# First attention of a fused decoder: the four late query projections one to a round in rounds 0 to 3

## The chip, the core and the metric

The kernel runs on one core of a Trainium2 chip. The metric is the device time of one launch in microseconds (us).

## What is computed

A decoder of two layers with the normalisation after each block. `x` is (4, 1024, 512) in float32: 4 batches, 1024 tokens, width 512. Each batch goes through six blocks:

```
x = layernorm(x + attention_A(x))       # 16 heads of 32, causal mask within the first 512 keys
x = layernorm(x + cross_attention_B(x, ctx))
x = layernorm(x + lora_experts_C(x))
x = layernorm(x + flow_attention_D(x))
x = layernorm(x + cross_attention_E(x, ctx))
x = layernorm(x + bitlinear_ffn_F(x))   # 512 -> 2048, depthwise conv, silu, 2048 -> 512
```

The change lies in attention A, the first attention:

```
q, k, v = x Wq^T, x Wk^T, x Wv^T              # 16 heads of 32
for each window of 512 queries:
    scores = q k^T / sqrt(32)
    scores = where(triu(1), -max, scores)     # the query's place in its window against the key's place
    out    = softmax(scores) v
A = out Wo^T
```

By the mask no query sees keys beyond the first 512, in either window, and within them only those up to its own place in the window.

## The kernel before, in words

All five engines walk one list of steps, which `schedule(b)` writes out for each of the four batches; every engine does its share of a step when it comes to it, and semaphores order the rest. Nothing else decides the order: TensorE's instruction stream, say, is exactly the steps that have TensorE work, in the list's order.

Projections. The queries of attention A are eight tiles of 128 x 512 (128 features, that is four heads, by a window of 512 tokens): tile n is feature group n // 2 and window n % 2. Each takes four matmuls of 128 x 512 in float32 on TensorE (`project`, L372), which the trace shows as eight records, and one evacuation from PSUM by ScalarE (L823). Tiles 0 to 3 are made ahead of the attention, those of batches 1 to 3 within the last block of the batch before. Tiles 4 to 7, the late ones, go into the attention itself (step `a_query` in `schedule`, L152 and L153) and are written to `a_q_late`.

Rounds. The attention's 2 windows x 16 heads x 4 query tiles of 128 are cut into 20 groups (`GROUPS`): one round for each, for four heads at a time, with one or two query tiles to a group, and two rounds at the end that only finish. In round i TensorE gets, in this order:

- the score block of group i, `a_score`: four banks of PSUM, one for each head, from the matmuls of queries and keys (L456) and one that adds the mask (L461 or L465)
- `a_turn` of heads 2 and 3 of group i - 1: transposes of the exponentials (L472)
- the late query projections, where the round has any
- `a_attend` of group i - 2 (in some rounds of more): the products with the values (L485), and `a_rows` (L495) in some rounds
- `a_turn` of heads 0 and 1 of group i

VectorE takes the maxima of a score block (L1054), ScalarE then writes the exponentials into `prob` (L778: ACTIVATE, and a read of its sum; one piece for each query tile). A transposed head goes through one bank of PSUM to `turned`: heads 0 and 2 by VectorE (L1104), heads 1 and 3 by ScalarE (L833). VectorE and ScalarE have one bank each for that, so the transposes of a head wait until the copy of the head two before is done. The transposes of head j also wait for its exponential.

Banks. The score blocks, the late projections and `a_rows` share a ring of five banks (`a_ring`): whoever claims the n-th bank waits until the use n - 5 has been freed, in order. A score block claims its four banks ahead of its first matmul (`scores = [a_ring.claim(...) ...]`). A bank of scores is freed by its exponential, that of a projection by its evacuation. ScalarE's own order in a round is: the exponential of head 0 of group i, the copy of head 3 of group i - 1, the exponentials of heads 1 to 3 (in round 0 all four at once), then the evacuation of the round's late projections, then the copy of head 1 of group i.

The functions that the change touches, as the profile numbers their lines:

Of the kernel before, what the change touches and what calls it, by code (L numbers as in the profile page):

```python
# [23 lines left out]
C = D // P  # L24
G = P // HD
T = S // P
W = 2
# [35 lines left out]
Q_SLOTS = 4  # L63
# [75 lines left out]
def schedule(b):  # L139

    steps = (WARM_UP if b == 0 else []) + [("a_begin",), ("weight", 3)]
    for i in range(len(GROUPS) + 2):
        g, k = divmod(i, 5)
        of_two_ago = {0: [("a_attend", i - 2, 0), ("a_attend", i - 2, 1)], 1: [("a_attend", i - 2, 0)],
                      2: [("a_rows", 2 * g), ("a_attend", i - 2, 0)],
                      3: [("a_attend", i - 3, 1), ("a_attend", i - 2, 0), ("a_attend", i - 2, 1)],
                      4: [("a_rows", 2 * g - 1), ("a_attend", i - 2, 0)]}
        if i < len(GROUPS):
            steps.append(("a_score", i))
        if 1 <= i <= len(GROUPS):  # L150
            steps += [("a_turn", i - 1, 2), ("a_turn", i - 1, 3)]
        if i < W:  # L152
            steps += [("a_query", W * C // 2 + 2 * i), ("a_query", W * C // 2 + 2 * i + 1)]  # L153
        if i >= 2:
            steps += of_two_ago[(i - 2) % 5]
        if k == 3 and g < C:
            steps.append(("a_recip", 2 * g))
        if k == 0 and i > 0:
            steps.append(("a_recip", 2 * g - 1))
        if i < len(GROUPS):  # L160
            steps += [("a_turn", i, 0), ("a_turn", i, 1)]
        if k == 4:
            steps.append(("a_divide", 2 * g))
        if k == 1 and i >= 2:
            steps.append(("a_divide", 2 * g - 1))
        if i == 12:
            steps += [("weight", 4), ("weight", 6)]
        if i == 18:
            steps.append(("weight", 5))
# [96 lines left out]
def sequence(nc, dram, sb, banks, sems):  # L266

    order = [step for b in range(B) for step in schedule(b)]
    q = sems
    now = [0]  # L270
# [1447 lines left out]
```

## Time and profile before

| | |
|---|---|
| median of 3 runs | 2674.35 us (2672.11 to 2677.51) |
| the profiled execution | 2672.16 us; its span from the first to the last instruction 2670.2 us |
| granted TensorE clock, mean | 0.982 |
| busy: TensorE matmuls | 2362.6 us, 88% of the span |
| busy: VectorE, ScalarE, GpSimd | 1578.5, 1234.4 and 703.3 us (59%, 46%, 26%) |
| DMA | 99.43 MB, mean 37 GB/s |

Shares of busy time are means over six blocks with different limits; a change to one block is read from that block's own stretch. The first attention's rounds run from 57 us, 712 us, 1367 us and 2019 us in the four batches. PE is TensorE's matmuls, DVE VectorE, ACT ScalarE. The clock is given as a share of full speed: 1.00 is 2.4 GHz, 0.50 is 1.2 GHz, and what lies between is the mean of a stretch that has both.

### The profile page before, as it was taken

The numbers are of one execution on the slowest core, as the hardware profiler recorded it, in microseconds if no ns is written. First come the engines' busy times: TensorE is split into PE (matmuls) and PEld (weight loads), VectorE is DVE, ScalarE is ACT, GpSimd is POOL, SyncE is SP. The second block draws the span as 40 slices with busy tenths as digits, with TensorE's granted clock in tenths as the row PEclk, the third lists the DMA queues.
The fourth block names the chain that finished last, engine by engine and source line by source line (L and its number), as shares of the span: only waits on it lengthen the run. The fifth ranks groups of instructions, "written<-read, shape, count | busy, mean of one in ns | idle before, by whom it ended". The sixth has DMA issues, their size and how long they took to land.

```text
span 2670.2 us, 37049 instructions
## 1 busy us (share of the span) xinstructions
PE 2362.6 (88%) x13016; PEld 1315.4 (49%) x13032; DVE 1578.5 (59%) x3089; ACT 1234.4 (46%) x2842; POOL 703.3 (26%) x1001
## 2 busy tenths in 40 slices
PE   8889999988878999898888999989888899998866
PEld 3555444545455544354546554444454655444343
DVE  4664634468676461547867655065786746515688
ACT  5753311268574422127857431212885733121495
POOL 0002321037301232013820213101480021410266
PEclk9999999999999999999999999999999999999989
DMA  8001100010300200000030111001003010100000
GB/s 293 17 10 55 43 16 32 0 48 9 112 14 10 70 28 16 32 16 32 9 125 2 50 30 28 32 16 48 1 17 117 2 56 23 44 0 1 1 1 32
DMA packets 58989, 99.43 MB, mean 37 GB/s; under 512 B 13365, under 2 KB 13749, under 8 KB 58297
## 3 DMA queue, kind: packets, MB, share of 16 engines
q1 hardware_dynamic: 58808, 97.06, 10.8%
q8 instruction: 109, 1.79, 0.3%
q14 instruction: 72, 0.58, 0.1%
HBM read 88.66 MB, written 8.39 MB: 36 GB/s over the span
## 4 chain that ended last, share of the span: by engine, by line
PE 67%; DVE 20%; ACT 8%; issue 4%; POOL 1%; DMA 0%; DVEq 0%; POOLq 0%; ACTq 0%; SPq 0%
PE psum L378 21%; PE psum L372 18%; DVE neg_max L1054 6%; PE psum L472 3%; PE psum L456 3%; PE psum L522 2%; PE psum L731 2%; PE psum L759 2%; DVE turned L1104 2%; ACT xT L801 2%; DVE f_a L1061 1%; PE psum L664 1%; DVE f_top L1340 1%; PE psum L542 1%; PE psum L593 1%
## 5 line engine op out<-in xcount | busy, mean ns | idle before, releaser
L372 PE MATMUL psum<-xT,weights 128*128 128x512 f32 x1152 | 509.3, 596 | 18.9 <-DMA weights<-in_a_k 10.2
L372 PEld LDWEIGHTS psum<-xT,weights 128*128 128x128 f32 x1152 | 215.0, 191 | 272.2 <-issue 254.0
L378 PE MATMUL psum<-weights,mixed 128*128 128x512 f32 x768 | 337.3, 594 | 3.1 <-DVE mixed L1285 3.1
L778 ACT ACTIVATE prob<-psum,neg_max 128x128 f32<-128x128 f32 (+3 forms) x512 | 265.0, 544 | 98.9 <-DVE neg_max L1054 98.9
L378 PE MATMUL psum<-weights,xT 128*128 128x512 f32 x640 | 289.0, 596 | 2.4 <-DVE recip L1242 1.6
L1378 POOL TENSOR_SCALAR var<-stats 128x1 f32<-128x1 f32 x192 | 61.6, 321 | 805.0 <-DVE stats L1005 805.0
L1054 DVE TENSOR_REDUCE neg_max<-psum 128x1 f32<-128x128 f32 (+3 forms) x512 | 210.9, 481 | 57.9 <-PE psum L461 29.7
L472 PE MATMUL psum<-ident,prob 128*128 128x128 f32 x1280 | 168.2, 274 | 82.9 <-DVE turned L1104 82.9
L1391 POOL TENSOR_TENSOR f_a<-f_a,f_z 128x256 f32<-128x256 f32 x256 | 199.5, 789 | 130.9 <-DVE f_a L1061 125.6
L378 PEld LDWEIGHTS psum<-weights,mixed 128*128 128x128 f32 x768 | 143.1, 190 | 180.1 <-issue 172.9
L1035 DVE TENSOR_TENSOR x<-psum,x 128x512 f32<-128x512 f32 x128 | 88.3, 690 | 223.4 <-PE psum L378 161.4
L472 PEld LDWEIGHTS psum<-ident,prob 128*128 128x128 f32 x1280 | 140.0, 141 | 105.7 <-ACT prob L778 95.4
L801 ACT COPY xT<-psum 128x512 f32<-128x512 f32 x128 | 66.4, 597 | 269.9 <-PE psum L411 269.9
L378 PEld LDWEIGHTS psum<-weights,xT 128*128 128x128 f32 x640 | 117.5, 190 | 142.2 <-issue 142.0
L731 PE MATMUL psum<-f_xqT,w 128*128 128x258 bf16 x1024 | 154.1, 281 | 28.2 <-DVE f_g L1330 24.7
L1061 DVE SCALAR_TENSOR_TENSOR f_a<-f_g,conv_w,f_a 128x256 f32<-128x256 f32 x256 | 173.4, 678 | 7.5 <-ACT f_a L958 7.0
L958 ACT ACTIVATE f_a<-f_g,conv_b,conv_w 128x256 f32<-128x256 f32 x256 | 152.7, 596 | 46.7 <-DVE f_g L1330 39.2
L1104 DVE COPY turned<-psum 128x512 f32<-128x512 f32 x160 | 109.6, 685 | 98.6 <-PE psum L472 98.6
L1414 POOL COPY a_spread<-a_rcp 128x512 f32<-128x512 f32 x32 | 19.8, 618 | 536.1 <-DVE a_rcp L1109 536.1
L1330 DVE TENSOR_TENSOR f_g<-psum,f_unit 128x258 f32<-128x258 f32 x256 | 106.3, 416 | 72.9 <-PE psum L731 72.8
L731 PEld LDWEIGHTS psum<-f_xqT,w 128*128 128x128 fp8e4 x1024 | 97.8, 100 | 85.9 <-DVE f_g L1330 35.6
L1043 DVE SCALAR_TENSOR_TENSOR d_tot<-d_sum 128x4 f32<-128x4 f32 x16 | 2.6, 161 | 230.1 <-ACT d_kT L887 229.7
(242 smaller groups left out, 4078.1 us busy)
## 6 DMA issues: line engine op xcount, KB each, us to landing
xT<-in_xT SPq DMA_DIRECT2D x8, 1024.0 KB, 6.2
x<-in_x SPq DMA_DIRECT2D x8, 1024.0 KB, 8.1
out<-x SPq DMA_DIRECT2D x16, 512.0 KB, 2.8
weights<-in_a_k SPq DMA_DIRECT2D x4, 1024.0 KB, 5.1
weights<-in_a_q SPq DMA_DIRECT2D x4, 1024.0 KB, 5.0
weights<-in_a_v SPq DMA_DIRECT2D x4, 1024.0 KB, 4.9
w1f<-in_w SPq DMA_DIRECT2D x4, 1024.0 KB, 14.8
w2f<-in_w SPq DMA_DIRECT2D x4, 1024.0 KB, 17.3
```

Source lines behind the costliest of these rows:

```text
L372: last = mm(bank[:, 0:n], weights[weight][:, c, heads(g)], rhs(c), start=(c == 0), stop=(c == C - 1))
L378: last = mm(bank, lhsT(c), weights[weight][:, c, :], start=(c == 0), stop=(stop and c == C - 1))
L472: last = nc.tensor.transpose(bank[:, heads(k)], sb["prob"][:, (G * i + j) % PROB_SLOTS, heads(k)], ident[:])
L731: last = mm(bank[:, 0:SUB + 2], sb["w1"][:, c, heads(m)], sb["f_xqT"][:, c, SUB * s:SUB * s + SUB + 2], start=(c == 0), stop=(c == C - 1))
L778: last = run(sb["prob"][:, slot, o:o + keys], bank[:, o:o + keys], ACT.Exp, bias=sb["neg_max"][:, n, qc, j:j + 1], accum_out=sb["a_sum"][: ...
L801: copy(xT[:, :, heads(t)], bank.rearrange("p (c n) -> p c n", c=C)).then_inc(act_ring.freed, 1)
L958: run(sb["f_a"][:, i, :], g[:, 1:SUB + 1], ACT.Identity, scale=sb["conv_w"][:, m, 1:2], bias=sb["conv_b"][:, m:m + 1]).then_inc(q["f_tap_d ...
L1054: last = v.tensor_reduce(sb["neg_max"][:, n, qc, j:j + 1], bank[:, o:o + P * (qc + 1)], AX.X, ALU.max, negate=True)
L1061: v.scalar_tensor_tensor(sb["f_a"][:, i, :], sb["f_g"][:, i, 2:SUB + 2], sb["conv_w"][:, m, 2:3], sb["f_a"][:, i, :], ALU.mult, ALU.add).t ...
L1104: v.tensor_copy(dst, turn_ring.take(dve, step)[:, 0:dst.shape[1]]).then_inc(turn_ring.freed, 1)
L1330: v.tensor_tensor(sb["f_g"][:, n % DEPTH, :], bank[:, 0:SUB + 2], sb["f_unit"][:, SUB * s:SUB * s + SUB + 2], ALU.mult).then_inc(dve_ring. ...
L1391: g_.tensor_tensor(a, a, sb["f_z"][:, n % DEPTH, :], ALU.add).then_inc(q["f_conv_done"], 1)
```

## The change

Round 0 had tiles 4 and 5, round 1 tiles 6 and 7. Now rounds 0, 1, 2 and 3 have tile 4, 5, 6 and 7. The place within the round is the same, behind the transposes of heads 2 and 3 of the group before and ahead of the attends.

```diff
@@ -149,8 +149,8 @@
             steps.append(("a_score", i))
         if 1 <= i <= len(GROUPS):
             steps += [("a_turn", i - 1, 2), ("a_turn", i - 1, 3)]
-        if i < W:
-            steps += [("a_query", W * C // 2 + 2 * i), ("a_query", W * C // 2 + 2 * i + 1)]
+        if i < W * C - Q_SLOTS:
+            steps.append(("a_query", Q_SLOTS + i))
         if i >= 2:
             steps += of_two_ago[(i - 2) % 5]
         if k == 3 and g < C:
```

`W` is 2, `C` is 4 and `Q_SLOTS` is 4.

TensorE's instructions in rounds 0 and 1 of each batch, from the mask of score 0 to the transposes that close round 1 (L372 the late projections, here counted as instructions, four to a projection; L472 the transposes of two heads; L456 and L461 score 1):

```order
 L465 MATMUL psum<-masks,ident_52 128x2x128 x4
-L372 MATMUL psum<-xT,weights 128x512 x8
+L372 MATMUL psum<-xT,weights 128x512 x4
 L472 MATMUL psum<-ident,prob 128x128 x8
 L456 MATMUL psum<-a_k,a_q 128x512 x4
 L461 MATMUL psum<-masks,ident_52 128x128 x4
 L472 MATMUL psum<-ident,prob 128x128 x8
-L372 MATMUL psum<-xT,weights 128x512 x8
+L372 MATMUL psum<-xT,weights 128x512 x4
 L472 MATMUL psum<-ident,prob 128x128 x8
```

Either round loses four of its eight projection matmuls; what stands around them stays.

TensorE's instructions in round 2, from score 2 to the transposes that close the round (L485 the attends of group 0):

```order
 L456 MATMUL psum<-a_k,a_q 128x256 x8
 L465 MATMUL psum<-masks,ident_52 128x2x128 x4
 L472 MATMUL psum<-ident,prob 128x128 x8
+L372 MATMUL psum<-xT,weights 128x512 x4
 L485 MATMUL psum<-turned,a_v 32x128 x16
 L472 MATMUL psum<-ident,prob 128x128 x8
```

A projection now stands between the transposes of group 1 and the attends of group 0; round 3 has the same addition. On ScalarE the four evacuations move with their projections. The streams of VectorE, GpSimd and the DMA queue are the same as before.

## Rows read from the trace of the kernel before

**Rows 1.** The page, chain of waits that ended last, by engine:
```profile
PE 67%; DVE 20%; ACT 8%; issue 4%; POOL 1%; DMA 0%; DVEq 0%; POOLq 0%; ACTq 0%; SPq 0%
```

**Rows 2.** Waits of TensorE, whole run (us in total, times, longest us):
```profile
PE psum L472 <- DVE turned L1104: 82.9, 76, 1.3
```

**Rows 3.** Timeline of TensorE, rounds 0 to 3 of batch 1:
```profile
start us, us, engine line op out<-in xcount [idle before <-releaser]
...
713.61 3.60 PE L372 MATMUL psum<-xT,weights 128*128 128x512 f32 x8
718.22 3.67 PE L372 MATMUL psum<-xT,weights 128*128 128x512 f32 x8 [1.01 <-ACT prob L778]
...
722.69 1.14 PE L456 MATMUL psum<-a_k,a_q 32*128 32x512 f32 x8
...
724.00 1.04 PE L472 MATMUL psum<-ident,prob 128*128 128x128 f32 x8
724.88 7.03 PE L372 MATMUL psum<-xT,weights 128*128 128x512 f32 x16
731.75 1.04 PE L472 MATMUL psum<-ident,prob 128*128 128x128 f32 x8
732.71 1.15 PE L456 MATMUL psum<-a_k,a_q 32*128 32x256 f32 x16
...
734.24 1.04 PE L472 MATMUL psum<-ident,prob 128*128 128x128 f32 x8
735.21 1.08 PE L485 MATMUL psum<-turned,a_v 128*32 128x128 f32 x32
737.60 1.06 PE L472 MATMUL psum<-ident,prob 128*128 128x128 f32 x8 [1.31 <-DVE turned L1104]
...
743.48 1.06 PE L472 MATMUL psum<-ident,prob 128*128 128x128 f32 x8 [1.31 <-DVE turned L1104]
```

**Rows 4.** Timeline of ScalarE, rounds 0 and 2 of batch 1:
```profile
717.87 0.20 ACT L778 ACTIVATION_READ_ACCUMULATOR prob<-psum,neg_max 128x1 f32 x1
...
718.77 0.21 ACT L778 ACTIVATION_READ_ACCUMULATOR prob<-psum,neg_max 128x1 f32 x1
...
720.57 0.24 ACT L778 ACTIVATION_READ_ACCUMULATOR prob<-psum,neg_max 128x1 f32 x1
720.66 0.64 ACT L823 ACTIVATE a_q_late<-psum 128x512 f32<-128x512 f32 x1
...
738.98 0.25 ACT L778 ACTIVATION_READ_ACCUMULATOR prob<-psum,neg_max 128x1 f32 x1
```

**Rows 5.** Timelines of ScalarE and TensorE, round 0 of batch 3:
```profile
2027.79 0.24 ACT L778 ACTIVATION_READ_ACCUMULATOR prob<-psum,neg_max 128x1 f32 x1
...
2029.91 1.14 PE L456 MATMUL psum<-a_k,a_q 32*128 32x512 f32 x8
```

**Rows 6.** Timeline of TensorE, end of the first attention in batch 0:
```profile
183.65 1.08 PE L485 MATMUL psum<-turned,a_v 128*32 128x128 f32 x32
184.66 3.63 PE L422 MATMUL psum<-w,ones 128*128 128x512 fp8e4 x16
```

**Rows 7.** Stretches: from:to and length in us, PE busy (records), granted clock, DMA:
```profile
700.00:706.00 6.00, 4.68 (x14) 0.72 0.00 0
2009.00:2015.00 6.00, 4.67 (x21) 1.00 0.00 0
480.00:492.00 12.00, 10.16 (x62) 0.72 0.01 1
...
713.00:744.00 31.00, 27.37 (x209) 1.00 0.70 234
```

**Rows 8.** Timeline of TensorE, flow attention of batch 0, last stage of two batches:
```profile
480.83 0.65 PE L649 MATMUL psum<-ident,d_inv 128*128 128x128 f32 x4 [1.31 <-ACT d_inv L906]
...
701.32 0.39 PE L756 MATMUL psum<-col_sum,off 128*128 128x512 f16 x1 [2.61 <-DVE x L1361]
...
2010.00 0.39 PE L756 MATMUL psum<-col_sum,off 128*128 128x512 f16 x1 [2.61 <-DVE x L1361]
```

## Prediction, made before the changed kernel was run

> **What bounds the kernel now.** I read the chain of waits first: TensorE holds 67% of it [rows 1]. Then what TensorE waits for: over the whole run its largest wait is for the turned copies of the first attention, 82.9 us in 76 waits [rows 2]. In rounds 0 to 3 of batch 1 I read its timeline [rows 3]. From the first late projection (713.61) to the transposes that close round 3 (743.48) there are 29.87 us, and three waits in them: 1.01 in round 0, until the first exponential has freed a bank, and 1.31 each at the ends of rounds 2 and 3, until VectorE has copied a turned head. Round 1 has none: its 9.06 us are solid work. So rounds 0 and 1 carry too much TensorE work for their waits, and rounds 2 and 3 too little. The change takes one projection out of each of the first two and puts one into each of the other two; what counts is how much of these falls into the 1.31 us waits, and what new wait opens in round 0.
>
> **The price of a projection.** Two of them take 724.88 to 731.75, 6.87 us [rows 3], so one takes 3.435 us. It is four instructions that the trace shows as eight records.
>
> **Round 0** has one projection fewer, but score 1 can't start 3.435 us earlier. It takes four banks of the ring of five; with the projection in the fifth, it needs all four banks of score 0 back, that is the last exponential of group 0. That ends at 720.57 + 0.24 = 720.81 [rows 4]. From such an end to the matmul that waits for it go 0.15 us (717.87 + 0.20 = 718.07 to 718.22) [rows 3, 4]. So score 1 starts at 720.96 in place of 722.69: **1.73 us gained**. In the last batch the same subtraction, 2029.91 - (2027.79 + 0.24 + 0.15), gives 1.73 too [rows 5]. TensorE then waits 1.17 us after the projection (717.05 to 718.22), 0.43 between the transposes of heads 0 and 1 (0.48 us each; the second exponential ends at 718.98), and 1.35 ahead of score 1: 2.95 in all, where it was 1.01.
>
> **Round 1** loses a whole projection if nothing else holds it. From score 1 to the transposes of its own group there would be 9.06 - 3.435 = 5.63 us of work. The chain beside it (maxima, exponential, copies of turned heads) takes 4.89 in round 2, 732.71 to 737.60, where it does end last [rows 3]. So the work ends last: **3.435 us gained**, with 0.74 to spare.
>
> **Rounds 2 and 3** gain a projection each. Without a wait, a round is transposes 0.96 (731.75 to 732.71), score and transposes of the group before 1.53 (732.71 to 734.24) and 0.88 (724.00 to 724.88), the projection 3.435, and the attends 1.01 (183.65 to 184.66, where work follows without a wait) [rows 3, 6]: 7.815 us. Before it was 5.85 (731.75 to 737.60) and 5.88 (to 743.48). So they cost **1.965 and 1.935 us**. No row shows attends right behind a projection; the join is bounded by 0 and by 0.09 a round, the difference between transposes followed by attends (0.97, 734.24 to the attends) and by a projection (0.88), and I take 0, since back-to-back projections show no seam. The waits are covered with room: the copies are ready 4.89 us after the score, and TensorE now comes for them after 7.815 - 0.96 = 6.86.
>
> **What else moves.** ScalarE's evacuation (0.64 us [rows 4]) goes with its projection. In round 2 it stands behind the exponentials, the last of which ends at 738.98 + 0.25 = 739.23 [rows 4], 6.52 us after score 2; the evacuation would end at about 7.2, and the copy behind it is wanted only after the transposes, at 7.8. The banks turn out otherwise: a score now needs all four exponentials of the group before, 6.52 + 0.15 = 6.67 us after the score before it, and comes at 7.815. VectorE, GpSimd and the DMA queue keep their order; the late queries are first read in round 10.
>
> **Sum.** 1.73 + 3.435 - 1.965 - 1.935 = 1.27 us a batch, 5.06 in four; with the join at its worst 1.09 and 4.34. From here on the sum is for TensorE at full clock.
>
> **The clock.** In all of these rounds the granted clock is 1.00, the higher level (2.4 GHz) [rows 7]. Elsewhere it falls to the lower one (1.2 GHz). Ahead of an output of the last stage TensorE waits 2.61 us [rows 8]; in one batch the clock behind it is 0.72 over 6 us, in another, behind the same 2.61, it stays at 1.00 [rows 7, 8]. In the flow attention, behind a wait of 1.31 among small matmuls, it is 0.72 over 12 us [rows 7, 8]. With single waits of 1.31 among this attention's own transposes and scores it stays at 1.00, as above. The new round 0 (1.17, 0.43 and 1.35 with four transposes between) lies between those that fell and those that held. No row settles how often it falls: from never to each time. I take one batch of four, as its waits are broken by the same transposes that held so far. Its price: 0.28 of 6 us, 1.68 us of TensorE time, in the short form; 3.36 in the long one. Some of it falls on the wait ahead of score 1, so I take 1.5. By the Trainium skill, "TensorE: Matmul & The Clock Gate", section "Why this matters for your kernels", idle gaps between bursts of matmuls are to be avoided, as a long one sends the engine back to half rate. It speaks against a change that lengthens the waits of round 0; the rows agree that it can happen, and show that it need not.
>
> The likeliest is 5.06 - 1.5 = 3.56 us. The profiled execution takes 2672.16 us, 1.96 more than its span, and stands 2.19 under the median of 2674.35; it would take 2668.6. On the median that is **2670.8 us**.
>
> **Rivals.**
> - No fall in any batch: 5.06, 2669.3 us. For it, the clock of 1.00 through rounds 0 to 3 with three waits [rows 7]; against it, that the waits of round 0 now add up to more than the 2.61 us behind which the clock fell in one batch.
> - Two or three falls: 2672.3 or 2673.8.
> - A fall in each batch, short: 5.06 - 6.0, so 2675.3. For it, the waits of round 0 are close to alike in all four batches [rows 3 to 5]; the 2.61 us wait behind which the clock held speaks against it [rows 7, 8]. [...]
> - **Slower:** a fall in each batch, long, as in the flow attention: 5.06 - 4 x 3.36 = -8.4, 2682.7 us. Place: from score 1 to the projection of round 1. It decides from 1.27 us lost per batch on. Against it: here a solid 5.6 us follows, there small matmuls did.
> - **Slower as well:** a wait as long as before stays at the ends of rounds 2 and 3, as ScalarE's evacuation delays the copies. Then they cost 3.435 each and the batch 1.73 + 3.435 - 6.87 = -1.7: 2681.2 us. It takes over 2 us more on a chain of 4.89.
> - The change doesn't bring forward score 1, because something that its banks hide now holds it, or the later rounds take it all back: no change, 2674.35.
>
> **How the numbers follow.** One fall 0.40, none 0.22, two or three 0.22, four short 0.05, four long 0.04, the wait that stays 0.03, nothing 0.04. A measurement of this kernel tells about 0.2% from no change, here 5.35 us, so the limits are 2669.0 and 2679.7. Below 2669.0 lie half of the case without a fall (0.11), a quarter of the one-fall case by scatter (0.10) and a trace of the rest: 0.22. Above 2679.7 the two slower ones, with a little taken off: 0.06. Between them 0.72. The range: down to 2667.0, the case without a fall less the 2.24 by which the median shown stands over its fastest run; up to 2674.5, three falls at the full 1.68.
>
> **What would show it.** From the first late projection to score 1 7.35 us, round 1 5.63, rounds 2 and 3 7.8 without a wait at their ends, and behind them rows as before. At full clock the four rounds take 28.6 us in place of 29.87. Wrong would be a clock under 1.00 in more than two batches, a wait for VectorE at the end of rounds 2 or 3, or a wait of TensorE at the head of scores 2 to 4.

## The result and the profile after

The changed kernel takes 2668.72 us (median of 20 runs), the kernel before beside it 2676.45 (20 runs). The ratio is 0.9975 [0.9968, 0.9982]: 6.7 us less, with 4.8 to 8.6 as the interval (the medians themselves lie 7.7 us apart; differences between kernels are taken from the ratios here and below). The measured time lies within the predicted range, 2.1 us under the predicted 2670.8, but the gain is larger than the 3.56 us of the sum. The profiled execution of the change took 2663.57 us (span 2661.7), the shortest of its 20; that of before, at 2672.16, is near the short end of its own, which go from 2671.86 to 2678.98. The 20 executions of the change spread over 9.9 us and go with the granted clock: the four under 2665 us have a mean of 0.981, the seven above 2672 us one of 0.978.

TensorE's timeline of the changed kernel, rounds 0 to 3 of batch 1 (start, length, line, operation, idle time before it and what ended that), answers to [rows 3]:

```profile
711.49 3.60 PE L372 MATMUL psum<-xT,weights 128*128 128x512 f32 x8
716.01 0.66 PE L472 MATMUL psum<-ident,prob 128*128 128x128 f32 x4 [0.92 <-ACT prob L778]
716.92 0.65 PE L472 MATMUL psum<-ident,prob 128*128 128x128 f32 x4 [0.26 <-ACT prob L778]
718.83 1.14 PE L456 MATMUL psum<-a_k,a_q 32*128 32x512 f32 x8 [1.26 <-ACT prob L778]
...
721.02 3.60 PE L372 MATMUL psum<-xT,weights 128*128 128x512 f32 x8
724.46 1.04 PE L472 MATMUL psum<-ident,prob 128*128 128x128 f32 x8
725.42 1.15 PE L456 MATMUL psum<-a_k,a_q 32*128 32x256 f32 x16
...
727.82 3.60 PE L372 MATMUL psum<-xT,weights 128*128 128x512 f32 x8
731.35 1.08 PE L485 MATMUL psum<-turned,a_v 128*32 128x128 f32 x32
732.36 1.09 PE L472 MATMUL psum<-ident,prob 128*128 128x128 f32 x8
733.38 1.15 PE L456 MATMUL psum<-a_k,a_q 32*128 32x128 f32 x16
...
735.79 3.60 PE L372 MATMUL psum<-xT,weights 128*128 128x512 f32 x8
739.32 1.08 PE L485 MATMUL psum<-turned,a_v 128*32 128x128 f32 x32
740.33 0.87 PE L472 MATMUL psum<-ident,prob 128*128 128x128 f32 x6
```

The four rounds end at 718.83, 724.46, 732.36 and 740.33, so they take 7.34, 5.63, 7.90 and 7.97 us, 28.84 in all. By the same rows before they took 9.08, 9.06, 5.85 and 5.88, 29.87 in all [rows 3]. That is 1.03 us a batch. The three waits in brackets are the new ones of round 0; ahead of the transposes at 732.36 and 740.33, where 1.31 us of waiting stood, there is none.

The waits of TensorE (engine and line waited for, us in total, times, longest), first in the whole run, which answers to [rows 2], then in 711 to 741:

```profile
PE psum L472 <- DVE turned L1104: 72.6, 68, 1.3
```

```profile
PE psum L456 <- ACT prob L778: 1.3, 1, 1.3
PE psum L472 <- ACT prob L778: 1.2, 2, 0.9
```

Eight waits for turned heads are gone, two in each batch, and 10.3 us with them (8 x 1.31 is 10.5). The window of the four rounds shows the clock (busy time of PE, PEld, DVE, ACT and POOL with counts, then granted clock, DMA share, GB/s):

```profile
711.00:741.00 30.00, 27.57 (x210) 15.98 (x207) 15.48 (x37) 20.52 (x67) 1.54 (x3) 1.00 0.64 209
```

The clock is 1.00, the 2.4 GHz level, throughout: the fall forecast behind round 0 for one batch did not come here, nor in the other three batches.

**Where the rest of the time went.** VectorE runs 3,979 instructions in both kernels in the same number and nearly the same order, so pairing them by number tells how far the change is ahead at any place. Starts of some pairs (us from the start of the span, as in the timelines):

| place | before us | after us | lead us |
|---|---|---|---|
| first steps of batch 0 | 40.63 | 39.57 | 1.06 |
| attention A of batch 0 done with these rounds | 120.08 | 118.02 | 2.06 |
| before A of batch 1 | 715.30 | 713.18 | 2.12 |
| behind its rounds | 759.66 | 756.54 | 3.12 |
| before cross attention B of batch 1 | 920.07 | 916.98 | 3.09 |
| behind its first products | 944.91 | 940.18 | 4.73 |
| before A of batch 2 | 1366.26 | 1361.34 | 4.92 |
| behind its rounds | 1420.22 | 1414.30 | 5.92 |
| behind B of batch 2 | 1599.37 | 1593.47 | 5.90 |
| before A of batch 3 | 2019.56 | 2013.75 | 5.81 |
| behind its rounds | 2070.26 | 2063.44 | 6.82 |
| before B of batch 3 | 2225.37 | 2218.59 | 6.78 |
| behind its first products | 2249.61 | 2241.18 | 8.43 |
| near the end | 2661.88 | 2653.42 | 8.46 |

So the 8.46 us of these two executions are 1.06 that were there before any changed round (in the other eight profiles the lead there lies between -0.55 and 1.20), 1.00, 1.00, 1.00 and 1.01 in the four attentions (4.01), 1.64 and 1.65 in the cross attentions of batches 1 and 3 (3.29), and 0.10 net in all the rest. The cross attention is not edited. TensorE waits in it 2.50 us for GpSimd in every batch; so in batch 1 of the kernel before and then of the change:

```profile
925.59 1.22 PE L551 MATMUL psum<-ident,b_spread 128*128 128x128 f32 x8 [2.50 <-POOL b_spread L1434]
```

```profile
922.50 1.21 PE L551 MATMUL psum<-ident,b_spread 128*128 128x128 f32 x8 [2.50 <-POOL b_spread L1434]
```

The four windows behind that wait, TensorE alone (busy time, count, granted clock, DMA share, GB/s), for the kernel before and then for the change:

```profile
270.00:276.00 6.00, 3.50 (x22) 1.00 0.09 22
926.00:932.00 6.00, 6.00 (x26) 0.72 0.00 0
1580.00:1586.00 6.00, 5.88 (x34) 1.00 0.00 0
2233.00:2239.00 6.00, 6.00 (x25) 0.72 0.01 3
```

```profile
269.00:275.00 6.00, 4.54 (x25) 1.00 0.02 4
924.00:930.00 6.00, 5.95 (x32) 1.00 0.00 0
1575.50:1581.50 6.00, 5.95 (x32) 1.00 0.00 0
2227.00:2233.00 6.00, 5.99 (x33) 1.00 0.00 0
```

In batches 1 and 3 the clock of before is 0.72 over these 6 us, and 0.28 x 6 = 1.68 us is what each of the two stretches gains when it is 1.00. That the net rest is 0.10 hides moves of both signs: between B of batch 1 and A of batch 2 the lead drops to 2.00 and comes back to 4.92, as falls in later blocks come in one kernel and not in the other.

### The profile page after: what moved, and what is told of

It is laid out like the page before. It is cut to its first block, busy times and chain, and to the rows that moved or that the text cites. A ratio compares the mean times of both kernels' runs of the same rounds, so it can differ in the third digit from the quotient of the medians.

```text
span 2661.7 us, 37049 instructions
## 1 busy us (share of the span) xinstructions
PE 2362.2 (89%) x13016; PEld 1317.9 (50%) x13032; DVE 1578.1 (59%) x3089; ACT 1234.2 (46%) x2842; POOL 702.3 (26%) x1001
## 4 chain that ended last, share of the span: by engine, by line
PE 68%; DVE 20%; ACT 7%; issue 4%; POOL 0%; DMA 0%; DVEq 0%; POOLq 0%; ACTq 0%; SPq 0%
PE psum L378 22%; PE psum L372 18%; DVE neg_max L1054 5%; PE psum L472 3%; PE psum L456 3%; PE psum L759 2%; PE psum L731 2%; PE psum L522 2%; DVE f_a L1061 2%; ACT xT L801 2%; DVE turned L1104 2%; PE psum L664 1%; DVE f_top L1340 1%; PE psum L740 1%; PE psum L542 1%
## 5 line engine op out<-in xcount | busy, mean ns | idle before, releaser
L372 PE MATMUL psum<-xT,weights 128*128 128x512 f32 x1152 | 508.5, 595 | 16.2 <-DMA weights<-in_a_k 10.2
L372 PEld LDWEIGHTS psum<-xT,weights 128*128 128x128 f32 x1152 | 214.4, 191 | 263.5 <-issue 245.3
L472 PE MATMUL psum<-ident,prob 128*128 128x128 f32 x1280 | 169.6, 275 | 76.1 <-DVE turned L1104 72.6
L472 PEld LDWEIGHTS psum<-ident,prob 128*128 128x128 f32 x1280 | 139.6, 141 | 100.7 <-ACT prob L778 91.0
```

Source lines behind the costliest of these rows:

```text
L372: last = mm(bank[:, 0:n], weights[weight][:, c, heads(g)], rhs(c), start=(c == 0), stop=(c == C - 1))
L472: last = nc.tensor.transpose(bank[:, heads(k)], sb["prob"][:, (G * i + j) % PROB_SLOTS, heads(k)], ident[:])
```

## The experiments

The theory: the four rounds gain about 1.0 to 1.3 us a batch by the terms of the prediction, whatever the clock does elsewhere; what is over that comes from falls of the clock outside the edited rounds. The rivals: the change by itself removes falls, so that the surplus belongs to it; or the join of projection and attends, or a fall behind round 0, sets the size.

### Two other plans for rounds 0 to 2

Tiles 4 and 5 stay in round 0, 6 goes into round 1, 7 into round 2 (two, one, one); only the table differs (this diff and the next two are against the kernel before):

```diff
-        if i < W:
-            steps += [("a_query", W * C // 2 + 2 * i), ("a_query", W * C // 2 + 2 * i + 1)]
+        steps += [("a_query", n) for n in {0: (4, 5), 1: (6,), 2: (7,)}.get(i, ())]
```

> Rounds 0, 1 and 2 get two, one and one late projections: only the move from round 1 to round 2 is done, round 0 stays as before. My theory (the rounds add up as their rows say): round 0 9.08 us from the first projection to score 1, round 1 5.63, round 2 7.9 without a wait at its end, round 3 5.9 with its wait of 1.31; 1.4 us a batch gained, 5.5 in four, so some 1.4 us faster than the change. Rival (the gain comes from starting score 1 earlier in round 0): 9.08 in round 0 and then no gain beyond 2 us in all.

Measured: 2670.89 us, ratio 0.9990 [0.9981, 0.9999] against 2674.58, 2.7 us less [0.3, 5.1]. TensorE's timeline of this kernel in batch 1 (columns as above):

```profile
714.54 3.60 PE L371 MATMUL psum<-xT,weights 128*128 128x512 f32 x8
719.15 3.67 PE L371 MATMUL psum<-xT,weights 128*128 128x512 f32 x8 [1.01 <-ACT prob L777]
...
723.63 1.14 PE L455 MATMUL psum<-a_k,a_q 32*128 32x512 f32 x8
...
729.25 1.04 PE L471 MATMUL psum<-ident,prob 128*128 128x128 f32 x8
...
737.15 1.09 PE L471 MATMUL psum<-ident,prob 128*128 128x128 f32 x8
...
743.07 1.06 PE L471 MATMUL psum<-ident,prob 128*128 128x128 f32 x8 [1.31 <-DVE turned L1103]
```

Rounds of 9.09, 5.62, 7.90 and 5.92 us, 28.53 in all: round 0 is as before, round 1 loses a projection, round 2 takes one, round 3 keeps its 1.31 us wait. That is 1.34 a batch, more than the change, and the pairing with before gives 1.34, 1.33, 1.33 and 1.35. Yet the run gains less than the change does. In its profile the lead from the end of A of batch 0 to A of batch 1 shrinks by 1.73 us, and from B of batch 2 to A of batch 3 by 4.1; in both the clock falls in the cross attention, where before it held, which is 1.68 of the one and 1.34 of the other. (In batches 1 and 3 it is the other way round, 1.63 and 1.64 gained, as in the change.)

Then one tile in round 0, two in round 1, one in round 2:

```diff
-        if i < W:
-            steps += [("a_query", W * C // 2 + 2 * i), ("a_query", W * C // 2 + 2 * i + 1)]
+        steps += [("a_query", n) for n in {0: (4,), 1: (5, 6), 2: (7,)}.get(i, ())]
```

> Rounds 0, 1 and 2 get one, two and one: only the move from round 0 to round 2 is done. My theory: round 0 7.34 us from the first projection to score 1 with 2.4 to 3 us of waits in it, round 1 9.06, round 2 7.9; 1.74 less 2.05, so 0.3 us a batch lost, 1.2 us slower than before in four, and more by 1.5 us for each batch whose clock falls behind round 0. Rival (the earlier score 1 is what pays): 4 us or more faster than before.

Measured: 2677.78 us, ratio 1.0009 [1.0000, 1.0018], 2.4 us more [0, 4.8]. In batch 1 the rounds take 7.34, 9.05, 7.91 and 5.91, 30.21 in all, 0.34 more than before; the pairing gives 0.35 or 0.36 lost in each batch. So the terms hold one by one: the second projection taken out of round 0 is worth 1.74 and one out of round 1 3.43, one put into round 2 costs 2.05, in the change and in these two plans alike.

### No projection in round 0

Tiles 4 and 5 go to round 1, 6 to round 2, 7 to round 3, so that round 0 has one long wait instead of three pieces:

```diff
-        if i < W:
-            steps += [("a_query", W * C // 2 + 2 * i), ("a_query", W * C // 2 + 2 * i + 1)]
+        steps += [("a_query", n) for n in {1: (4, 5), 2: (6,), 3: (7,)}.get(i, ())]
```

> Round 0 gets no late projection, rounds 1, 2 and 3 two, one and one: TensorE waits some 4.6 us in one piece behind score 0. By the rows, at full clock: score 1 6.45 us after the end of score 0 (9.08 before), round 1 9.06, rounds 2 and 3 7.9 and 8.0; 2.63 less 2.05 less 2.09, so 1.5 us a batch lost, 6 us slower than before. Theory that a wait in this place lets the clock fall: a granted clock under 1.00 behind it in at least half of the batches, and another 1.5 us for each, up to 12 us slower. Rival (the clock holds here however long the wait): 1.00 in all four batches and 6 us.

Measured: 2679.47 us, ratio 1.0016 [1.0007, 1.0025], 4.3 us more [1.9, 6.7]. Its timeline of TensorE in round 0 of batch 1, and its windows there in the four batches:

```profile
715.99 0.61 PE L464 MATMUL psum<-masks,ident 128*128 128x256 bf16 x4
720.96 2.02 PE L471 MATMUL psum<-ident,prob 128*128 128x128 f32 x8 [4.36 <-ACT prob L777]
722.91 2.09 PE L455 MATMUL psum<-a_k,a_q 32*128 32x512 f32 x8
```

```profile
60.00:70.00 10.00, 7.70 (x35) 0.83 0.20 73
718.00:728.00 10.00, 7.04 (x33) 0.66 0.97 338
1374.00:1384.00 10.00, 7.26 (x34) 0.83 0.99 338
2029.00:2039.00 10.00, 6.90 (x33) 0.83 0.94 328
```

Behind one wait of 3.72, 4.36, 4.07 and 4.07 us in the four batches the clock falls each time, and in batch 1 the transposes and the score block behind it take 2.02 and 2.09 us where 1.04 and 1.14 are their lengths at full clock. The attentions lose 2.85, 2.69, 2.61 and 2.60 us, 10.75 in all, where 6 were expected without a fall and up to 12 with one in each batch. The run loses only 4.3, less than either. Part of the difference is that in this profile the cross attention has no fall in any batch, which gives back 1.64 in each of batches 1 and 3. So a fall can be had at this very place; the change's three waits of 0.92, 0.26 and 1.26 us, with transposes between them, do not bring it. They are also shorter in sum, 2.44 us, so this does not tell whether the transposes between them or the shorter wait holds the clock. One projection in round 0, and so waits in three pieces, is what five experiments besides the change's own profile have (the plan one, two, one, the change again, the change with either padding, and halves): in these six profiles, 24 batches in all, the clock behind round 0 is 1.00 each time.

### Work added behind the attention

Two matmuls of 308 columns into a claimed bank, whose results the next product overwrites, at the first output rows of the attention (`out_rows`), in the change and in the kernel before; then one of them in the change:

```diff
+        if stage == STAGE_A and w == 0 and t == 0:
+            for n in (308, 308):
+                mm(bank[:, 0:n], sb["mixed"][:, w, 0, heads(t)], weights[weight][:, 0, 0:n], start=True, stop=True)
```

The two add 1.03 us of TensorE to each batch, 4.1 in all, about what the rounds gave: the one asks whether the gain is only the attention's length, the other what 4.1 us cost by themselves.

> The change, with two more matmuls of 308 columns at the head of the first output of the first attention in each batch, whose result is overwritten: 1.03 us of solid TensorE work a batch, which makes each batch as long as before. Theory that the rounds give 4.1 us and the rest of the 6.7 us comes from where in time the later stages fall and so from the granted clock there: the time is back at that of the kernel before, within 2 us. Rival (the change itself saves clock falls): 2.5 us faster than before remain.

> The kernel before with the same two matmuls in each batch: 1.03 us more TensorE work a batch, nothing else. If work simply adds, 4.1 us slower than before. If a batch's length also decides how often the clock falls in the later stages, the difference is off 4.1 by 2 us or more, to either side, with the granted clock of the runs moving with it.

> The change with one more matmul of 308 columns a batch, 0.51 us of work. If work simply adds: 4.0 from the rounds less 2.05, so 2.0 us faster than before. If the length of a batch decides the clock falls of the later stages, off that by 2 us or more to either side, as in the two padded kernels.

Measured, against the kernel before: the change with both 2678.28 us, ratio 1.0007 [0.9997, 1.0016], 1.9 more [-0.8, 4.3]; the kernel before with both 2681.46, ratio 1.0026 [1.0015, 1.0036], 7.0 more [4.0, 9.6]; the change with one (`(308,)`, 0.51 us a batch, 2.05 in all) 2673.36, ratio 0.9991 [0.9982, 1.0000], 2.4 less [0.0, 4.8]. By the difference of two comparisons the two thus cost the change 8.6 us, more than the 6.7 gained, and the one 4.3, each about twice its own length; in the kernel before they cost 7.0, where 4.1 lies just inside the interval, so that run settles nothing alone. (Its profile has the fall in the cross attention in all four batches, two more than before; 4.1 + 2 x 1.68 is 7.5.) The attention itself gained 0.99 or 1.00 a batch in both padded versions, as without padding. What differs most is the flow attention D. TensorE's windows there in batches 0 to 2, for the change with both and for the change run again without:

```profile
430.50:436.50 6.00, 6.00 (x29) 0.72 0.30 116
1086.00:1092.00 6.00, 6.00 (x28) 0.72 0.33 127
1741.50:1747.50 6.00, 6.00 (x29) 0.72 0.31 119
```

```profile
429.50:435.50 6.00, 6.00 (x28) 1.00 0.11 41
1081.00:1087.00 6.00, 6.00 (x33) 1.00 0.19 72
1733.00:1739.00 6.00, 6.00 (x28) 1.00 0.13 47
```

The padding stands three blocks ahead of this stretch and touches nothing in it; in this profile the clock falls in all three. (With one matmul it falls there in batches 0 and 2, in the first profile of the change in batch 1 alone, in the kernel before in batch 2 alone.) The two profiles are extremes: the padded one, at 2680.15 us, is the longest of its 11 executions, four of which took 2672.57 to 2674.77, and the other, at 2663.40, the shortest of its 6.

If the two matmuls cost their own 4.1 us and the change kept its 6.7, the padded change would be 2.6 us ahead of the kernel before, and that lies outside the interval. But the kernel before paid 7.0 for them, and 6.7 gained less 7.0 lies inside it. So the rival that the surplus belongs to the change by itself is not ruled out by these times; what the profiles show is that stages nobody edited change their clock from one kernel to the next.

### The late queries in half tiles

Tile 4 stays whole in round 0; tiles 5 to 7 are made in halves of 256 columns, one half to each of rounds 1, 2, 3, 4, 7 and 8 (the schedule's part of the edit, against the change):

```diff
-        if i < W * C - Q_SLOTS:
-            steps.append(("a_query", Q_SLOTS + i))
+        if i == 0:
+            steps.append(("a_query", 4))
+        steps += [("a_half", *u) for u in {1: [(5, 0)], 2: [(5, 1)], 3: [(6, 0)],
+                                           4: [(6, 1)], 7: [(7, 0)], 8: [(7, 1)]}.get(i, ())]
```

The step `a_half` is `a_query` with 256 columns: four matmuls into a bank of the same ring, and an evacuation by ScalarE of half the size.

> Tile 4 whole in round 0, tiles 5 to 7 in halves of 256 columns, one each in rounds 1, 2, 3, 4, 7 and 8; four matmuls and an evacuation more for each tile. A half is 1.74 us of TensorE work against waits of 1.2 to 1.3. With the fifth bank taken, a score needs the last exponential of the group before, 6.67 us after the score before where there are two query tiles. So round 0 1.74 us shorter than before, round 1 4.5 shorter, rounds 2, 3, 7 and 8 0.8 longer each, round 4 0.5 longer: 2.5 us a batch gained in the rounds, 10 us in four, give or take 3 for the clock falls of the later stages. Rival (the banks cost more than I think, or the halves run slower than half a projection): less than 1 us a batch, as the change or worse.

Measured: 2665.26 us, ratio 0.9961 [0.9947, 0.9975], 10.4 us less [6.7, 14.2]. Its timeline of TensorE in batch 1:

```profile
711.61 3.60 PE L373 MATMUL psum<-xT,weights 128*128 128x512 f32 x8
...
723.24 1.07 PE L480 MATMUL psum<-ident,prob 128*128 128x128 f32 x8 [0.49 <-DVE turned L1115]
...
730.90 1.15 PE L464 MATMUL psum<-a_k,a_q 32*128 32x128 f32 x16 [0.34 <-ACT prob L786]
```

From the first projection (711.61) to score 9 (768.40) it takes 56.79 us, where before took 713.61 to 773.24, 59.63: 2.84 less. From score 0 to score 9 the four batches gain 2.58, 2.84, 2.56 and 2.73, 10.7 in all. Round 0 keeps its waits in three pieces; in the rounds with a half what is left is 0.49 at the end of round 1 and 0.34 ahead of scores whose bank the last exponential still holds. In its profile the cross attention runs at 0.72 in all four batches, so the time came although the clock there was at its worst. It is the shortest median of the study; its interval overlaps that of the change, so that it beats the change is likely and not shown.

### The change once more

The changed kernel without an edit, on another chip.

> The change as it is, a second time, for its falls. The rounds of the first attention give 3.9 us in four batches. If what lies beyond that in the first comparison (6.7 us) belongs to the lengths of this kernel's batches, the ratio is near 0.9975 again and the profile shows the cross attention without a fall in most batches. If it was the draw of those runs, the ratio comes nearer to 0.9985 and the profile shows another set of falls; the first attention itself keeps 1.00 in rounds 0 to 3 in all four batches under either.

Measured: 2665.52 us beside 2675.40, ratio 0.9970 [0.9958, 0.9982], 8.0 us less [4.8, 11.2]. The pairing gives 1.00, 1.00, 1.01 and 1.02 in the four attentions, and again 1.63 and 1.64 in the cross attentions of batches 1 and 3, where the clock held in all four batches. So the surplus came twice with this kernel.

## Why the prediction was right and where it failed

- **Round 0: right.** 1.74 us measured, 1.73 forecast; score 1 does wait for the last exponential of group 0. The waits there are 2.44 in all where 2.95 was given, mostly since the timeline gives the projection 3.60 us and the transposes of a head 0.66 and 0.65, where the estimate took 3.435 and 0.48.
- **Round 1: right.** 3.43 for 3.435, without a wait.
- **Rounds 2 and 3: mis-sized.** They cost 2.05 and 2.09 in place of 1.965 and 1.935. "The join is bounded by 0 and by 0.09 a round ..., and I take 0": it is the upper bound, as 727.82 to 731.35 is 3.53 against 3.435. In round 3 the transposes behind attends take 1.02 (732.36 to 733.38) instead of 0.96 as well. The batch gains 1.03, not 1.27: 4.1 in four in place of 5.06. That the waits at the ends of both rounds would be gone, and ScalarE's evacuation fit ahead of the copy, was right.
- **The clock behind round 0: wrong.** "I take one batch of four": it fell in none of the four batches, nor in the 20 batches of the five further profiles with one projection in round 0. The 1.5 us of loss in the sum were not there.
- **"Behind them rows as before": wrong, and the larger miss.** The rows behind are the same instructions, but not at the same clock. In the profiled pair 3.29 us of the 8.46 come from two falls that the kernel before has in the cross attention and the change does not, and 1.06 from a stretch ahead of any edit.

The 3.56 us of the forecast thus stand beside 4.0 to 4.1 shown in the rounds and 6.7 measured. In the profiled pair what lies beyond the rounds is mainly moves of the clock in stages that nobody edited, 0.28 x 6 us a time, of either sign. That the other 2.6 or so of the whole comparison are the same is likely and not shown, as the other executions have no trace. Their mean granted clock does not show it: it averages 0.979 in the change's 20 and 0.980 in its 6 of the second comparison, and 0.979 to 0.980 in the three sets of the kernel before that have it; a mean does not tell at which work the clock fell.

The plan with two tiles in round 0 shows the opposite sign: it gains 5.35 in its attentions and 2.7 in the run. What decides in which batch the clock falls behind the same wait is not settled. It differs between kernels whose batches differ by about 1 us, and in the flow attention of batch 1 between two executions of the changed kernel itself; no run here gives a rule for it. Whether the 2.6 us stay with this change after another edit was tried with the paddings alone; there they did not show, but the padding's own cost is not known well enough to tell.

That the forecast came within 2.1 us of the measured 2668.72 is in part luck. Its base, the median of 3 runs, lay 2.1 us under that of 20, which covered half of the 4.2 us between the medians' 7.7 and the 3.56 forecast; and the 1.0 us too much in the rounds stood against 1.5 taken off for a fall that did not come.

## What to carry to other kernels

Price a moved piece of work round by round, from the wait it falls into and the wait it opens: four such terms, taken from one timeline, held within 0.16 us each, and summed up in two other plans. A change of a few microseconds in a long kernel also moves every later stretch against the clock's falls, and these can be as large as the change; so judge it by the stage it edits, paired instruction by instruction, beside the median. A new wait can bring the clock down behind it: here one whole wait of about 4 us did so each time, and pieces of at most 1.26 us, 2.44 in all, never did.

## What was not expected of the hardware

- The clock falls or holds behind an identical wait. In the cross attention TensorE waits 2.50 us for GpSimd; behind it the clock was 0.72 in two batches of four in the kernel before, in none of eight in the change's two profiles, and in all four both with half tiles and in the padded kernel before. By the Trainium skill, "TensorE: Matmul & The Clock Gate", section "Why this matters for your kernels", a long idle gap between bursts sends the engine back to half rate. The whole waits of 3.72 to 4.36 us in round 0 agree, four times of four; the waits of 2.50 us fit it in some batches and not in others.
- A projection followed by attends (whose loaded operand has 32 columns) takes 3.53 us to the next start, one followed by transposes 3.44 (721.02 to 724.46).
- 1.03 us of plain matmuls in each batch, 4.1 us in four, cost the kernel before 7.0 us [4.0, 9.6], and the change 8.6 by the difference of two comparisons.
